# Block set-up and first maxima of eight-head attention overlapped across blocks, values four at once, masked keys left out of one-head attention

## The edit

In eight-head attention, GpSimd now splits and stacks the three bf16 parts, into buffers of their own, and ScalarE takes both the tokens and the turned heads out of PSUM; the work for block I + 1 is issued during heads 0, 1, 4 and 5 of block I, and the maxima two heads ahead go on across the end of a block (QT has two slots). Output turning and projection of block I are issued during the first head of block I + 1. Within a batch only; a new batch begins with its own set-up. The values of four key tiles are issued together, one to each group of 32 output columns, with PT holding four pairs. Banks 0 and 1 alone take the maxima, tokens and turned heads. The layer norm ahead of it writes its result to DRAM, chunk by chunk, instead of to N, which is released, and the attention reads each chunk back by DMA. In one-head attention the diagonal chunk of keys is cut to (j + 1) x 112 in every step.

```diff
@@ -625,7 +649,12 @@
                     if not tail or s + 2 < RING:
                         centre(t + 2, (s + 2) % RING)
                     dve.wait_ge(inverted.s, inverted.at(t + 1))
-                    nc.vector.tensor_tensor(N[:, chunk(t)], xc[:, s, :], rstd[:, s, :], ALU.mult).then_inc(done.s, 1)
+                    if keep:
+                        dst = N[:, chunk(t)]
+                    else:
+                        dve.wait_ge(stored[s].s, t * 4 - s * 4 + 16)
+                        dst = out[:, s, :]
+                    nc.vector.tensor_tensor(dst, xc[:, s, :], rstd[:, s, :], ALU.mult).then_inc(done.s, 1)
 
                 for t in range(2):
                     centre(t, t)
...
                 first = b * (TPC * sum(range(1, TPB // TPC + 1))) + (TPC * (I * (I + 1) // 2) + j * (I + 1))
                 yield I, j, t % 2, b * TPB + t, first
 
+        def width(I, j, c):
+
+            return CH if c < I else (j + 1) * TILE
+
...
                             if c < I:
                                 nc.vector.tensor_copy(dst, src).then_inc(s_read.s, 1)
                             else:
-                                nc.vector.tensor_tensor(dst, src, masks[:, j, :], ALU.add).then_inc(s_read.s, 1)
+                                nc.vector.tensor_tensor(dst, src, masks[:, j, 0:w], ALU.add).then_inc(s_read.s, 1)
                         dve.wait_ge(s_read.s, s_read.at(g + I + 1))
-                        nc.vector.tensor_reduce(rmax[:, s:s + 1], row[:, s, 0:(I + 1) * CH], AX.X, ALU.max).then_inc(row_max.s, 1)
...
+                            w = width(I, j, c)
+                            nc.tensor.matmul(ps[0:TILE, 2 * s + c % 2, 0:w], qh[:, s, :], K[:, c * CH:c * CH + w],
                                              start=True, stop=True).then_inc(s_done.s, 1)
...
 
                         pe.wait_ge(pt_ready.s, pt_ready.at(g + c + 1))
-                        for t in range(TPC):
-                            first, last = c == 0 and t == 0, c == I and t == TPC - 1
+                        count = width(I, j, c) // TILE
+                        for t in range(count):
+                            first, last = c == 0 and t == 0, c == I and t == count - 1
                             ins = nc.tensor.matmul(ps[0:TILE, 6 + s, 0:C], PT[:, c % 2, t * TILE:(t + 1) * TILE],
                                                    V[:, c * TPC + t, :], start=first, stop=last)
...
+                    sp.wait_ge(tok_done.s, i * TPC)
+                    sp.dma_start(ncs[:], k.n_rows[ds(i, 1)].rearrange("a c t -> (a c) t")).then_inc(ncs_in.s, 16)
 
...
+                    def values(I, h):
+                        pool.wait_ge(tok_copied.s, (b * NI + I + 1) * TPC)
+                        pool.wait_ge(oh_ready.s, oh_ready.at(head0(b, I, h) - 1))
+                        pool.sem_inc(passed.s, 1)
+                        g.tensor_copy(Vh[:, h % 2, 0:(I + 1) * TPC, 0:D],
+                                      V[:, 0:(I + 1) * TPC, h, :]).then_inc(vh_ready.s, 1)
+
+                    def split_tokens(I, pair):
+
+                        it = b * NI + I
+                        n = it * 8 + pair * 4
+                        flat = lambda t: t[:, 2 * pair:2 * pair + 2].rearrange("p t a c -> p (t a c)")
+                        q, p0, p1, p2 = flat(qk), flat(part[0]), flat(part[1]), flat(part[2])
+                        pool.wait_ge(stacked.s, stacked.at(it * 2))
+                        pool.wait_ge(tok_copied.s, it * TPC + 2 * pair + 2)
+                        pool.sem_inc(passed.s, 1)
+                        g.tensor_copy(p0, q).then_inc(split.s, 1)
+                        pool.wait_ge(split.s, split.at(n + 1))
+                        g.tensor_tensor(q, q, p0, ALU.subtract).then_inc(split.s, 1)
+                        pool.wait_ge(split.s, split.at(n + 2))
+                        pool.sem_inc(passed.s, 1)
+                        g.tensor_copy(p1, q).then_inc(split.s, 1)
+                        pool.wait_ge(split.s, split.at(n + 3))
+                        g.tensor_tensor(p2, q, p1, ALU.subtract).then_inc(split.s, 1)
+
+                    def stack_parts(I, a):
+
+                        it = b * NI + I
+                        pool.wait_ge(split.s, split.at(it * 8 + 8))
+                        pool.wait_ge(turned.s, turned.at(it * H))
+                        pool.sem_inc(passed.s, 1)
+                        for r in range(6):
+                            ins = g.tensor_copy(stack[a][:, :, :, r * D:(r + 1) * D],
+                                                part[(Q_PARTS, K_PARTS)[a][r]][:, :, a, :].rearrange("p t (h d) -> p t h d", d=D))
+                        ins.then_inc(stacked.s, 1)
+
+                    split_tokens(0, 0)
+                    split_tokens(0, 1)
+                    stack_parts(0, 0)
+                    stack_parts(0, 1)
+                    values(0, 0)
+                    values(0, 1)
+                    for I in range(NI):
+                        following = I + 1 < NI
+                        values(I, 2)
+                        if following:
+                            split_tokens(I + 1, 0)
+                        values(I, 3)
+                        if following:
+                            split_tokens(I + 1, 1)
+                            stack_parts(I + 1, 0)
+                        values(I, 4)
+                        if following:
+                            stack_parts(I + 1, 1)
+                        for h in range(5, H):
+                            values(I, h)
+                        if following:
+                            values(I + 1, 0)
+                            values(I + 1, 1)
...
                     act.sem_inc(q.s, q.credit)
+                act.wait_ge(const_ready.s, 1)
                 with act.Fori(0, B) as b:
+                    def tokens_out(I, t):
+                        it = b * NI + I
+                        act.wait_ge(tok_done.s, it * TPC + t + 1)
+                        act.wait_ge(split.s, split.at(it * 8))
+                        nc.scalar.activation(qk[:, t, :, :].rearrange("p a c -> p (a c)"), ps[0:TILE, t % 2, 0:2 * C], ACT.Copy)
+                        nc.scalar.activation(V[:, I * TPC + t, :, :], ps[0:TILE, t % 2, 2 * C:3 * C].rearrange("p (h d) -> p h d", d=D),
+                                             ACT.Copy).then_inc(tok_copied.s, 1)
+
+                    def heads_turned(I, h):
+                        act.wait_ge(turned.s, turned.at(head0(b, I, h) + 1))
+                        nc.scalar.activation(QT[0:ROWS, I % 2, h, :], bank16(h % 2)[0:ROWS, 0:CH], ACT.Copy)
+                        nc.scalar.activation(KT[0:ROWS, h, I * CH:(I + 1) * CH], bank16(h % 2)[0:ROWS, CH:2 * CH],
+                                             ACT.Copy).then_inc(heads_out.s, 1)
+
+                    def max_out(I, h):
+                        act.wait_ge(mrow_turned.s, mrow_turned.at(head0(b, I, h) + 1))
...
+                    def tokens(I, t):
+
+                        it = b * NI + I
+                        pe.wait_ge(ncs_in.s, it * 16 + 16)
+                        if t >= 2:
+                            pe.wait_ge(tok_copied.s, it * TPC + t - 1)
+                        nc.tensor.matmul(ps[0:TILE, t % 2, 0:3 * C], ncs[:, t * TILE:(t + 1) * TILE], wqkv[:],
+                                         start=True, stop=True).then_inc(tok_done.s, 1)
...
+                    def m_unit(I, h, u):
+
+                        j, c = u // (I + 1), u % (I + 1)
+                        pe.wait_ge(sm_read.s, sm_read.at(unit0(b, I, h) + u - 1))
+                        w = CH if c < I else (j + 1) * TILE
+                        nc_ins = nc.tensor.matmul(ps[0:TILE, u % 2, 0:w], QT[0:ROWS, I % 2, h, j * TILE:(j + 1) * TILE],
+                                                  KT[0:ROWS, h, c * CH:c * CH + w], start=True, stop=(c < I))
+                        if c == I:
+                            nc_ins = nc.tensor.matmul(ps[0:TILE, u % 2, j * TILE:w], identb[:], tri[:], start=False, stop=True)
+                        nc_ins.then_inc(sm_done.s, 1)
...
+                    def quad_values(I, h, n):
+
+                        pe.wait_ge(p_ready.s, p_ready.at(pair0(b, I, h) + 2 * n + 2))
+                        if n == 0:
+                            pe.wait_ge(vh_ready.s, head0(b, I, h) + 1)
+                            pe.wait_ge(oh_ready.s, oh_ready.at(head0(b, I, h)))
+                        for kt in range(4 * n, 4 * n + 4):
+                            e = kt // 2
+                            q0 = CH // 2 if e == 2 * I + 1 and I > 0 else 0
+                            c0 = TILE * (kt - 4 * I) if n == I > 0 else 0
+                            col = VC * (kt % 4)
+                            slot = (2 * (h % 2) * (I + 1) + e) % 4
+                            ins = nc.tensor.matmul(ps[col:col + VC, 7, c0:CH], Vh[:, h % 2, kt, :],
+                                                   PT[:, slot, kt % 2, c0 - q0:CH - q0],
```

(138 more changed lines are left out.)

386 lines of the change are left out of this document (153 added, 233 removed).

## The program it belongs to

```python
# one-head attention (a2): h is the layer-normed x, D = 128, L = 3136
q, k, v = h @ Wq, h @ Wk, h @ Wv
s = q @ k.T / sqrt(L) + NEG * (1 - causal)
x = x + softmax(s) @ v

# eight-head attention (a3): 8 heads of 16
q, k, v = split(h @ w_attn)
x = x + concat_heads(softmax(where(causal, q @ k.T / sqrt(16), -inf)) @ v) @ w_proj
```

## The kernel as it stood

| what | value |
|---|---|
| device time, median of 3 | 16900.88 us (16899.46 to 16902.25) |
| the profiled execution's own time | 16904.68 us |
| its span | 16902.9 us |
| granted TensorE clock, mean of the span | 0.828 |
| busy of the span | PE 73%, DVE 63%, ACT 41%, POOL 33% |
| eight-head attention, first and last row maxima | start at 9824.5 and 14514.1 us |
| 10500 to 12600 us, inside eight-head attention | PE 1807.40, DVE 1184.60, ACT 847.94 of 2100 us, clock 0.86 |

### One profiled run, no edit

The page is one execution under the profiler, slowest core; times in us unless marked ns, Lnnn a source line. Parts: engine busy times, 40 slices in busy tenths (PEclk is TensorE's granted clock), DMA queues, the critical chain, the costliest instruction groups (busy, mean ns, idle before and its releaser), DMA issues. The chain is left out here.

```text
span 16902.9 us, 256854 instructions
## 1 busy us (share of the span) xinstructions
PE 12347.7 (73%) x73520; PEld 6002.9 (36%) x73520; DVE 10566.6 (63%) x15591; ACT 7000.3 (41%) x14256; POOL 5494.1 (33%) x3681
## 2 busy tenths in 40 slices
PE   8957775777577757777888878978888888744444
PEld 4523332333233323334655233333333333322323
DVE  6689988998899989995544455555555555300000
ACT  5645544554355535553333133434434334422222
POOL 0058875888488848880000000000000000000000
PEclk9979887998799979998998888988888888855555
DMA  0023322333133313330000000000000000000000
GB/s 20 2 64 88 87 74 56 87 87 80 49 89 87 85 45 87 88 88 4 1 1 2 0 1 1 1 1 1 1 1 1 1 1 1 1 2 2 2 2 17
DMA packets 409133, 551.67 MB, mean 33 GB/s; under 512 B 48705, under 2 KB 407497, under 8 KB 408010
## 3 DMA queue, kind: packets, MB, share of 16 engines
q1 hardware_dynamic: 408106, 538.80, 12.3%
HBM read 525.77 MB, written 12.85 MB: 32 GB/s over the span
## 5 line engine op out<-in xcount | busy, mean ns | idle before, releaser
L1682 PE MATMUL ps<-l_hC,ident 128*128 128x392 f32 x8192 | 3505.7, 558 | 666.4 <-POOL l_hC L1941 437.3
L1941 POOL TENSOR_TENSOR l_hC<-l_G,l_Cs 128x784 f32<-128x784 f32 x2048 | 3555.1, 1752 | 556.6 <-PE ps L1682 364.2
L2047 DVE TENSOR_TENSOR_SCAN l_G<-ps,l_G 128x786 f32<-128x786 f32 x2048 | 3625.3, 1783 | 13.3 <-POOL l_G L1925 13.0
L1821 ACT ACTIVATE ps<-l_dt,l_A 128x392 f32<-128x392 f32 x4096 | 2247.6, 580 | 2521.5 <-DVE l_G L2047 2508.6
L945 DVE TENSOR_REDUCE a_maxes<-ps 112x1 f32<-112x448 f32 (+3 forms) x3584 | 1949.3, 577 | 1004.2 <-PE ps L1072 669.2
L1018 ACT ACTIVATE a_PT<-ps 112x896 f32<-112x896 f32 (+1 forms) x1792 | 1569.4, 877 | 1769.7 <-PE ps L1095 1340.8
L1682 PEld LDWEIGHTS ps<-l_hC,ident 128*128 128x128 f32 x8192 | 1591.4, 210 | 1988.3 <-POOL l_hC L1941 953.8
L1436 PE MATMUL ps<-rnn_y,rnn_v 128*32 128x4 f32 x25088 | 907.5, 205 | 1215.2 <-ACT rnn_y L1415 1150.5
L1118 PE MATMUL ps<-a_PT,a_Vh 112*32 112x448 f32 (+3 forms) x7168 | 1680.6, 541 | 1.5
L2027 DVE TENSOR_TENSOR l_G<-l_dtu,ps 128x784 f32<-128x784 f32 x1536 | 1460.6, 951 | 212.0 <-PE ps L1659 171.6
L897 POOL TENSOR_TENSOR a_junk<-a_zero 112x1 f32<-112x1 f32 x224 | 66.7, 298 | 4568.8 <-ACT a_oT L1033 3512.5
(11 more groups left out here) (313 smaller groups left out, 16389.7 us busy)
## 6 DMA issues: line engine op xcount, KB each, us to landing
l_Cs<-l_bc_rows SPq DMA_DIRECT2D x2048, 196.0 KB, 3.0
l_Bs<-l_bc_rows SPq DMA_DIRECT2D x512, 196.0 KB, 3.2
ld_xin<-in_x_dram SPq DMA_DIRECT2D x28, 224.0 KB, 2.8
l_bc_rows<-l_projs SPq DMA_DIRECT2D x128, 49.0 KB, 2.7
out_dram<-st_out SPq DMA_DIRECT2D x28, 224.0 KB, 2.5
a_bias<-in_rpb_laid_dram SPq DMA_DIRECT2D x1, 868.0 KB
a_masks<-in_causal_masks_dram SPq DMA_DIRECT2D x1, 784.0 KB
l_spread_dt<-in_spread_bc_dram SPq DMA_DIRECT2D x1, 768.0 KB
```

The costliest lines, as they stand in the source:

```text
L1682: nc.tensor.matmul(ps[:, Y_BANK + ct, 0:CS], k.ident[:], hC[:, n % HCS, ct, :], start=(n == 0), stop=(n == NS - 1)).then_inc(y_done.s, 1)
L1821: ins = nc.scalar.activation(cts(a_buf(n % 2))[:, ct, :], dt[:, p, ct, :], ACT.Exp, scale=A[:, kk, ct, n:n + 1])
L1941: nc.gpsimd.tensor_tensor(hC[:, n % HCS], cts(G[:, n]), Cs[:, n % CSS, :].unsqueeze(1).to_broadcast([C, CT, CS]), ALU.mult).then_inc(hc_re ...
L2047: v.tensor_tensor_scan(run(G[:, n], kk), run(a_buf(n % 2), kk), run(G[:, n], kk), 0.0, ALU.mult, ALU.add).then_inc(scan_done.s, 1)
```

## Expected

The prediction took both attentions to be bound by TensorE or by what it waits for in order. Its terms, 600 + 370 + 320 + 100 - 150 = 1,240 us, gave 15,660 us, 8 times in 10 between 15,350 and 15,990.

## On the chip

Change in run time: -6.5%.

The changed kernel takes 15,791.17 us (median of 3, 15,779.97 to 15,830.03) against 16,900.88 us: a ratio of 0.9349, 95% interval 0.9324 to 0.9374. The prediction was 15,660 us, between 15,350 and 15,990.

A forecast was written before the change was run, and what follows sets the result against it.

The forecast's parts named there:

- Four value products overlap as two did: Eight-head attention, value products: four column groups overlap as two already do, where four records last 0.95 us together.
- That is worth 0.44 us a pair, and 600 us after VectorE limits: Eight-head attention, values: 0.44 us less a pair, 790 us over 1,792 pairs, counted as 600 because VectorE limits next.
- First maxima, 370 us: Heads 0 and 1: 896 units alone cost 535 us, beside the previous block's last heads 0.2 us each; gain 370 us.
- Set-up, 320 us: Eight-head attention: 23 us of set-up goes beside heads in 24 of 28 blocks; 320 us, output turning and projection included.
- 150 held back: Loss of 150 us: two banks serving maxima, tokens and turned heads, TensorE's in-order waits, and a possibly lower clock.
- A denser TensorE may be granted a lower clock, part of 150 us: Counted against the change: a denser TensorE may get a lower clock, within a 150 us loss shared with other items.
- TensorE waits in order for ScalarE and GpSimd: Counted against the change, within the 150 us: TensorE's in-order waits for GpSimd and ScalarE, above all in short first blocks.
- GpSimd could need five times the 10.42 us for splitting and stacking: Strongest slower case, set-up: TensorE stands for it, 28 x 29 us more, about 17,240 us; chance of slower 0.03.
- One-head attention, 100 us: One-head attention: 168 of 1,792 key tiles go, 9.4%, with TensorE busy 1121.23 of 1296 us; about 100 us gained.

## Review

### Why the prediction was right, and which terms were mis-sized

The measured 1,110 us have two causes in eight-head attention, and each is worth more with the other in place. The larger is the overlap across blocks. With four values kept, putting set-up and first maxima of each block back to its start costs 881 us (16,672 against 15,791 us); putting the first maxima alone back costs 476 us. In the trace, head 0 of blocks 1 to 6, where this serial work stood, fell from 1,664 to 391 us over the four batches. The second cause is the four value products at once: with the overlap kept, issuing them as pairs again costs 673 us. But the overlap needed a new form of set-up and of first maxima, which costs 264 us where it isn't hidden. With that taken off, the overlap's 881 us are 617, and the two causes are about alike.

One chain of differences gives the whole. The 87 us are read from the traces of the kernels before and after. The 264 us are the measured 177 us by which a kernel with serial blocks and values in pairs, as before, but with the new form of set-up and first maxima, is slower than the kernel before, and those 87. The other steps are measured one by one.

| step from the kernel before | us |
|---|---|
| masked keys left out of one-head attention | -87 |
| set-up by GpSimd and ScalarE through DRAM, first maxima from two banks for six, still serial | +264 |
| four value products at once, blocks still serial | -404 |
| set-up overlapped | -405 |
| first maxima overlapped | -476 |
| sum | -1,108 |

The split depends on the order of the steps: with the overlap in place, the four values are worth 673 and 688 us in two orders of the pairs, and with pairs the overlap is worth 598 us (17,076 against 16,479). So the overlap is worth 598 to 881 us, or 334 to 617 without the 264, and the four values 404 to 688. Most of the difference of 283 us lies in heads 5 to 7, where the hidden work stands: they grow by 519 us with four values and by 750 with pairs. Why they do was not taken apart. The clock differs too: TensorE had 426 us at half clock in these heads with four values, 845 with pairs in the order of the kernel before, and 416 with pairs in another order that took as long.

Point by point:

- *Four value products overlap as two did.* Right: eight records last 0.96 us where four lasted 0.95 us. The Trainium skill says it in TensorEngine Tiling (Array Packing), Key Properties: tiles of the array work independently, and loads and products of different ones run in parallel. The trace agrees, at 0.96 for 0.95 us.
- *That is worth 0.44 us a pair, and 600 us after VectorE limits.* The 600 us are 0.33 us for each of 1,792 pairs. A head of the last block with maxima beside it went from 26.1 to 22.0 us, 0.29 us a pair, and without maxima from 20.2 to 17.1 us, 0.22 us a pair. Over the kernel the step gave 404 us with the blocks serial and 673 or 688 us with the overlap, on either side of the 600; the prediction has no term for what one part does to the other. In the last two heads, which have no maxima, a quad (four value products) recurs every 2.48 us. Scores, an exponential and the quad wait for one another in turn there:

```profile
10627.38 0.96 PE L1197 MATMUL ps<-a_PT,a_Vh 112*32 112x448 f32 x8
...
10628.89 1.73 ACT L1080 ACTIVATE a_PT<-ps 112x896 f32<-112x896 f32 x2 [0.49 <-PE ps L1173]
10629.86 0.16 PEld L1197 LDWEIGHTS ps<-a_PT,a_Vh 112*32 112x32 f32 x8 [1.04 <-ACT a_PT L1080]
10629.86 0.96 PE L1197 MATMUL ps<-a_PT,a_Vh 112*32 112x448 f32 x8 [0.63 <-ACT a_PT L1080]
```

  With maxima VectorE is busy 16.93 of 22.00 us, and TensorE and VectorE take turns over two banks:

```profile
10521.90:10543.90 22.00, 20.09 (x136) 9.05 (x132) 16.93 (x37) 12.96 (x17) 0.56 (x1) 1.00 0.01 2
```

  So VectorE was not a wall of its own; what shrank was its wait behind the values, from once in two maxima to once in four.
- *First maxima, 370 us.* Mis-sized downwards: 476 us. At the start of blocks they cost 721 us in the new form and not 535, as they come from two banks there (28 took 18.4 us, where six banks had given 28 in 14.3 us), and the first exponentials and copies wait there too; how the rest divides was not taken apart. Beside heads 5 to 7 they cost 294 us, 0.34 us a unit for 864 units and not 0.2.
- *Set-up, 320 us.* As an overlap 405 us, above the term. What the prediction missed is that the hidden work had grown: in the serial form it is 264 us dearer than in the kernel before, with the first maxima. At the start of block 6, 28 first maxima took 14.3 us from six banks and 18.4 us from two, for each of two heads, and the first maximum came 30.9 us after the last reciprocal for 26.3 us.
- *The sum of these terms.* Overlaps and values were to give 600 + 370 + 320 = 1,290 us, less 150 held back, 1,140. They gave 881 + 404 - 264 = 1,021 us. The dearer form alone cost more than the 150 us held back for two banks, waits in order and the clock together. And no term stands for what values and overlap add to each other, 283 us; that the total came within 131 us of the measured time is in part luck, as the 600 us for the values lie between their worth without the overlap and with it.
- *A denser TensorE may be granted a lower clock, part of 150 us.* Wrong in sign for the stage. Its mean granted clock rose from 0.86 to 0.89. Half speed being 0.5, that is 2 x 0.14 x 4,760, about 1,330 us at half clock before, and 2 x 0.11 x 3,773, about 830 us after. Before, 1,088 us of it lay in head 0 of blocks 1 to 6 with the blocks' starts, where TensorE stood waiting; after, 41 us lie there, but 426 in heads 5 to 7, which had 52. From the last head of block 5 to the first of block 6 the granted clock was 0.71 before and 1.00 after:

```profile
10723.28:10810.86 87.58, 68.68 (x288) 29.41 (x289) 62.41 (x167) 20.94 (x32) 2.86 (x6) 0.71 0.00 1
```

```profile
10477.21:10499.81 22.60, 21.37 (x142) 9.80 (x138) 17.54 (x38) 13.71 (x18) 0.56 (x1) 1.00 0.00 1
```

  The first line is the kernel before, the second the changed one, over the same two heads' ends: 87.6 us became 22.6. How much of the gain is the clock's was not taken apart.
- *TensorE waits in order for ScalarE and GpSimd.* Right in kind. With four values, head 5 of block 5 took 20.6 us and head 6 14.6 with the blocks serial. With the turned heads beside them, by way of ScalarE in two copies of 0.55 us each, they took 26.3 and 18.5 us, and with the next block's first maxima as well 26.2 and 24.2. So the turned heads stretch head 5, and more than half of head 6's growth is the first maxima's.
- *GpSimd could need five times the 10.42 us for splitting and stacking.* This way to a slower kernel did not come about: 14.6 us of splits and stacks for a block, where VectorE had taken 10.2. The 10.42 us, which the prediction first gives to the stacks alone, were TensorE's wait for splits and stacks together. The case was also priced low: five times 10.42 us was set against the whole 23 us, of which splits and stacks were only a part, so it would have added 42 us a block and not 29.
- *One-head attention, 100 us.* 87 us. TensorE's busy time fell by some 84 us (1,114.8 us in 7843 to 9129.5 before, 1,030.9 us after), 7.5% where 9.4% of the key tiles are left out, and the granted clock stayed (0.94 and 0.93):

```profile
7843.00:9129.50 1286.50, 1114.76 (x6617) 792.23 (x6617) 646.98 (x1180) 445.33 (x692) 0.00 (x0) 0.94 0.00 1
```

### What to carry to other kernels

Look first for places where the pipeline of a loop is drained and filled again: here filling 24 of them gave 881 us, more than the inner loop's best trick, and it paid although the moved work grew by 264 us on the way. When products are batched to share the array, size the gain by the engines that wait behind them, and not by the products' own saving. Price the overlap and the inner change in both orders; here each was worth some 280 us more with the other in place.

### What the hardware showed that was not expected

- Two orders of the same instructions, in the changed kernel with values in pairs, differ by a half-clock stretch. A head of block 5 took 45.98 us at a granted clock of 0.51 and 33.56 us at 0.85; it repeated to 0.02 us in all four batches. In the slower order TensorE ran at full clock, stood twice for ScalarE's copies of the turned heads, and then ran at half clock for 50 us, though 99% busy:

```profile
10556.50 0.40 PE L1141 MATMUL ps<-a_identb,a_q_stack 112*96 112x112 bf16 x4 [0.67 <-ACT a_KT L1066]
...
10557.37 0.61 PE L1141 MATMUL ps<-a_identb,a_q_stack 112*96 112x112 bf16 x4 [0.27 <-ACT a_KT L1066]
```

```profile
10537.00:10557.00 20.00, 19.06 (x118) 7.99 (x117) 12.95 (x28) 11.31 (x16) 0.51 (x1) 1.00 0.01 1
10557.50:10608.00 50.50, 50.11 (x149) 16.79 (x150) 19.89 (x40) 13.95 (x19) 0.56 (x1) 0.50 0.00 0
```

  The Trainium skill, in TensorE: Matmul & The Clock Gate, under the psum-queue failure mode, tells of a kernel whose short idle times between groups of products made the clock swing between its two levels. This trace agrees in that the clock fell after short idle times (0.67 and 0.27 us), but it did not swing back: it stayed at 0.50 for the next 50 us. What exactly sets off the fall was not tried.
- More activity was no cure here: small products that fill TensorE's waits for the turned heads raised the stage's clock from 0.89 to 0.91, and the kernel took 116 us more.
- GpSimd subtracts 512 float32 elements a partition in 1.15 us; VectorE took 1.22 us for 1,024 of them with one input from PSUM, and 1.23 us with both from SBUF.
